# Where the second residual of a gated cross-attention block is formed: from GpSimd and a held tile to one scaled, shifted copy on ScalarE

## The chip, the cores and the metric

The kernel runs on one core of one Trainium2 chip. Its metric is the device time of one execution in microseconds, the median of several runs. A core has TensorE (PE, with its weight loads as PEld), VectorE (DVE), ScalarE (ACT), GpSimd (POOL) and SyncE (SP, which issues the DMAs here).

## What is computed

Two blocks in a row on x (2 x 512 tokens, width 1024). The first is cross-attention over 1024 keys with 32 heads of 128 and a bias and a mask; the second is a small memory lookup on the normalised tokens, with a gate per token. Cut to what matters:

```python
x = x + jnp.tanh(g_xattn[0]) * xattn(_layernorm(x), ctx, mask, bias, Wq, Wk, Wv, Wo)

def ffn(h, ...):                       # h = _layernorm(x), 1024 wide
    query = h @ Wq.T                   # 64 wide
    top_scores, top_idx = jax.lax.top_k(router_scores(query), 8)
    w = softmax(attn(query, aux_keys[top_idx]) + log_rel[top_idx])
    aux_out = (w @ aux_values[top_idx]) @ Wvd.T @ Wvu.T
    u = uncertainty(h)                 # var(h), and gelu(h @ Wu1.T + bu1) @ Wu2.T
    gate = jax.nn.sigmoid(gate_w1 * clipped(u) + gate_bias)
    gate = jnp.where(gate < 0.05, 0.0, gate)
    return h + gate[..., None] * aux_out

x = x + jnp.tanh(g_ffn[0]) * ffn(_layernorm(x), ...)
```

So the output is x + tanh(g) h + tanh(g) gate aux_out, with h = (x - mean) * rstd per token. The term x + tanh(g) h is the residual of the title.

## The kernel before, in words

The tokens are eight tiles of 128 (xs_n(0) to xs_n(7), 128 x 1024 each, xs0 and xs1_n in the profile). Attention runs head by head and leaves its transposed output in DRAM. Then come three sweeps over the 32 heads (`rest_tight`, one function per engine), each for the product with Wo of some of the tiles: sweep 0 for tiles 0 to 3, sweep 1 for tiles 4 and 5, sweep 2 for tiles 6 and 7 (SWEEP_TILES). In each head ScalarE rounds the weights of a head (`split_wo`, the high part), VectorE makes the low part from the difference, and TensorE multiplies (`sweep_head`, three passes per product).

The second block runs inside the sweeps, one unit (the tiles of one sweep) behind: unit 0 in sweep 1, unit 1 in sweep 2, unit 2 in the tail, when no sweep is left beside it. A unit's steps: VectorE takes mean and variance (`stats_n`, `rstd_n`) and writes h to a slot of hs_n (`normal_n`); TensorE transposes h (`turn_n`), ScalarE and VectorE copy its high and low part to hT (`take_n`); TensorE makes the query (`query_n`) and 256 hidden units in two halves (`units_n(unit, 0, c)` and `units_n(unit, 1, c)`, eight chunks c each); then the scores against 256 slots for each tile (`slots_n`), copied by ScalarE, from which VectorE picks the top 8 (`pick_n`). ScalarE does gelu (`gelu_n`), TensorE the small product behind it (`learned_n`), ScalarE the sigmoid as a tanh (`sig_n`) and the exponentials of the picks (`weigh_n`). These are transposed (`turn_n(PROB_AT[unit])`), multiplied with the values (`mix`), and copied as a high and a low part (`mix_high`, `mix_low`). `memory(j)` multiplies the mix with Wvu for the half tile j (tile j // 2, columns (j % 2) * 512 on). VectorE turns the gate and the sum of exponentials into one coefficient per token (`gate_n`, `coef_n`, for EARLY = tiles 0 to 5 and LATE = tiles 6, 7). The output half tile is then coefficient times the product plus the residual.

The order is written out by hand: each engine has its own list of calls, and semaphores with constant targets tie them. Who does what with the residual and the output before:

- GpSimd, `rest_tight`: when the transposes of a tile's h are done, it multiplies h by tanh(g) in place (L966) and adds it to x (L968); sum_step counts these.
- Tiles 0, 1, 2 (BY_POOL): ScalarE multiplies the product by the coefficient into hs_n (`scale_n`, scaled), GpSimd adds it to x (L971, pool_out).
- Tiles 3 to 7: VectorE evicts the product in one instruction (`memory_n`, L1615, out_done).
- SyncE stores the tiles in the order 0, 3, 1, 4, 2, 5, 6, 7.

TensorE reuses two pairs of accumulators (turn_ps and the halves of score_ps) for the products `memory(j)`, so each product waits until the one two places back in its pair is read. The wait and the table of accumulators stand in `n_out` and `memory`; OUT_ORDER sets the order of the products.

## Time and profile before

| | us |
|---|---|
| median of 3 runs | 1280.07 (1279.67 to 1284.48) |
| the profiled execution | 1280.75 |
| its span | 1278.9 |
| TensorE busy | 1215.6 (95%) |
| VectorE busy | 825.2 (65%) |
| ScalarE busy | 586.4 (46%) |
| GpSimd busy | 187.6 (15%) |

The span runs from the first to the last event on the core; some 1.9 us lie around it. Times such as 1263.77 are microseconds from the span's start. TensorE's busy share says little by itself, since matmuls are pipelined. What an idle engine waited for is in brackets at a row's end.

### The profile page before, as it was taken

Reading aid. Unit: us, or ns where it says so; the run is one execution under the profiler, and the core shown is the slowest. Engines: PE = TensorE matmul, PEld = TensorE weight load, DVE = VectorE, ACT = ScalarE, POOL = GpSimd, SP = SyncE. Lnnn points to the kernel's source line nnn. Section 1 sums busy time; section 2 is a strip of 40 time slices with the busy share of each in tenths; the row PEclk is TensorE's granted clock in tenths of the full one; section 3 lists DMA queues with packets and bytes.
Section 4 is the critical chain, followed back from the end, with each engine's and each line's share of the span. In section 5 each row is a group of like instructions: output and inputs, shape, how many; then the busy total and the mean of one; then the engine's idle time right before and its main releaser. Section 6 shows DMA issues by size and latency. Waiting matters only on the chain.

```text
span 1278.9 us, 19525 instructions
## 1 busy us (share of the span) xinstructions
PE 1215.6 (95%) x6463; PEld 1058.0 (83%) x6463; DVE 825.2 (65%) x1873; ACT 586.4 (46%) x1220; POOL 187.6 (15%) x283
## 2 busy tenths in 40 slices
PE   2799999999999999999999999799999999999986
PEld 2689889899899898898898898688888787788864
DVE  6777777777777777777777777522222664565465
ACT  2355555555555555555555555521111333453533
POOL 0112112112112112121121121000000051011022
PEclk9799999999999999999999999899999999999988
DMA  8244454454454453553553545665555576576613
GB/s 260 70 130 131 120 170 123 126 170 117 139 161 113 150 155 109 157 149 109 166 141 108 173 134 175 177 253 189 192 192 196 197 268 213 189 237 221 239 66 134
DMA packets 195761, 208.45 MB, mean 163 GB/s; under 512 B 14594, under 2 KB 146692, under 8 KB 195524
## 3 DMA queue, kind: packets, MB, share of 16 engines
q1 hardware_dynamic: 195652, 207.12, 51.5%
q8 instruction: 53, 0.87, 0.3%
q14 instruction: 56, 0.46, 0.1%
HBM read 169.33 MB, written 37.75 MB: 162 GB/s over the span
## 4 chain that ended last, share of the span: by engine, by line
PE 90%; DVE 5%; ACT 2%; DMA 1%; issue 1%; DVEq 0%; SPq 0%; ACTq 0%
PE proj_ps L2207 27%; PE turn_ps L2350 10%; PE score_ps L2350 10%; PE turn_ps L1858 9%; PE proj_ps L1858 8%; PE proj_ps L2350 3%; PE turn_ps L1844 3%; PE score_ps L1844 3%; PE proj_ps L2392 2%; PE head_ps L2269 2%; PE out_ps L2269 2%; PE out_ps L2350 2%; PE head_ps L2350 2%; PE score_ps L2243 1%; PE proj_ps L2328 1%
## 5 line engine op out<-in xcount | busy, mean ns | idle before, releaser
L1031 DVE TENSOR_TENSOR wo_n<-wo_in,wo_n 128x1024 fp32r<-128x1024 f32 x96 | 126.6, 1320 | 219.6 <-ACT wo_n L2673 219.4
L945 POOL TENSOR_TENSOR bias_n<-bias_n,hide_n 128x160 f32<-128x160 f32 x256 | 136.9, 559 | 653.0 <-DMA bias_n<-in_fside_Bx32xSxS_dram 601.0
L2673 ACT ACTIVATE wo_n<-wo_in 128x1024 fp32r<-128x1024 f32 x96 | 101.7, 1059 | 255.5 <-PE out_ps L2350 139.6
L2207 PE MATMUL proj_ps<-xnT_p,wq 128*128 128x512 f32 x768 | 182.5, 393 | 1.4 <-DVE xnT_p L1031 1.4
L2207 PE MATMUL proj_ps<-xnT_p,wq_odd 128*128 128x512 f32 x768 | 181.3, 392 | 0.3 <-DVE wq_odd L1031 0.3
L2207 PEld LDWEIGHTS proj_ps<-xnT_p,wq 128*128 128x128 f32 x768 | 143.9, 189 | 31.3 <-DVE xnT_p L1031 1.8
L2207 PEld LDWEIGHTS proj_ps<-xnT_p,wq_odd 128*128 128x128 f32 x768 | 143.0, 188 | 29.9 <-DVE wq_odd L1031 0.6
L1858 PE MATMUL turn_ps<-ctxT_n,wv 128*128 128x320 f32 x768 | 163.8, 322 | 0.0
L2949 ACT ACTIVATE probs_n<-probs_n,row 128x160 f32<-128x160 f32 x256 | 109.5, 428 | 111.3 <-DVE row L1395 108.1
L2350 PE MATMUL turn_ps<-wo_n,oT_in 128*128 128x512 f32 x576 | 149.0, 394 | 0.0
L2350 PE MATMUL score_ps<-wo_n,oT_in 128*128 128x512 f32 x576 | 146.3, 390 | 0.0
L2673 ACT ACTIVATE qT_p<-proj_ps 128x512 fp32r<-128x512 f32 x64 | 38.3, 598 | 197.5 <-PE proj_ps L2207 197.5
L2350 PEld LDWEIGHTS score_ps<-wo_n,oT_in 128*128 128x128 f32 x576 | 108.1, 188 | 22.9
L2350 PEld LDWEIGHTS turn_ps<-wo_n,oT_in 128*128 128x128 f32 x576 | 106.3, 188 | 22.6 <-issue 1.3
L1858 PE MATMUL proj_ps<-ctxT_n,wk 128*128 128x320 f32 x768 | 119.5, 312 | 1.4 <-DVE ctxT_n L1031 1.4
L1858 PEld LDWEIGHTS proj_ps<-ctxT_n,wk 128*128 128x128 f32 x768 | 115.4, 190 | 1.6 <-DVE ctxT_n L1031 1.6
L1858 PEld LDWEIGHTS turn_ps<-ctxT_n,wv 128*128 128x128 f32 x768 | 114.2, 189 | 0.0
L1401 DVE TENSOR_TENSOR bias_n<-score_ps,bias_n 128x160 f32<-128x160 f32 x128 | 41.2, 322 | 71.6 <-PE score_ps L2244 63.3
L966 POOL TENSOR_SCALAR hs_n<-hs_n,scal 128x1024 f32<-128x1024 f32 x8 | 23.2, 2906 | 413.2 <-PE proj_ps L2328 413.2
L1032 DVE SCALAR_TENSOR_TENSOR qT_p<-proj_ps,qT_p 128x512 fp32r<-128x512 f32 x64 | 44.3, 692 | 52.9 <-ACT qT_p L2673 50.1
L1031 DVE TENSOR_TENSOR pT_n<-turn_ps,pT_n 64x512 fp32r<-64x512 f32 (+1 forms) x96 | 65.9, 686 | 1.5
L2673 ACT ACTIVATE pT_n<-turn_ps 64x512 fp32r<-64x512 f32 (+1 forms) x96 | 53.5, 591 | 1.2 <-PE turn_ps L1844 0.7
(252 smaller groups left out, 1863.1 us busy)
## 6 DMA issues: line engine op xcount, KB each, us to landing
wo_in<-in_L_xattn_Wo_dram SPq DMA_DIRECT2D x96, 512.0 KB, 4.0
oT_dram<-oT_n SPq DMA_DIRECT2D x64, 512.0 KB, 3.9
bias_n<-in_fside_Bx32xSxS_dram SPq DMA_DIRECT2D x256, 80.0 KB, 2.1
raw<-in_L_xattn_Wk_dram SPq DMA_DIRECT2D x32, 512.0 KB, 5.1
raw<-in_L_xattn_Wq_dram SPq DMA_DIRECT2D x32, 512.0 KB, 5.6
raw_v<-in_L_xattn_Wv_dram SPq DMA_DIRECT2D x32, 512.0 KB, 4.0
oT_in<-oT_dram SPq DMA_DIRECT2D x32, 512.0 KB, 4.0
oT_in<-oT_dram SPq DMA_DIRECT2D x64, 256.0 KB, 2.7
```

The lines of the kernel that those rows point to most:

```text
L945: nc.gpsimd.tensor_tensor(bias_n[:, n, :], bias_n[:, n, :], hide_n[:, n, :], ALU.add).then_inc(bias_masked, 1)
L1031: return V.tensor_tensor(dst, src, hi.bitcast(F32), ALU.subtract)
L1032: return V.scalar_tensor_tensor(out=dst, in0=src, scalar=scale, in1=hi.bitcast(F32), op0=ALU.mult, op1=ALU.subtract)
L1401: V.tensor_tensor(bias_n[:, t, :], SCORE_BANKS[t % 4][:, KW:2 * KW], bias_n[:, t, :], ALU.add).then_inc(low_added, 1)
L1844: last = pe.transpose(dst[:, n * P:n * P + rows], blk, ident[0:rows, 0:rows])
L1858: return pe.matmul(dst[:, 0:cols.stop - cols.start], w[m][:, a, c * DH:(c + 1) * DH], src[:, b, c, cols], start=(n == 0), stop=(n == 3 * N ...
L2207: return pe.matmul(dst[:, 0:cols.stop - cols.start], weights[:, a, c * DH:(c + 1) * DH], src[:, b, c, cols], start=(n == 0), stop=(n == 3 ...
L2269: mm = pe.matmul(PV_BANKS[n // 2][:, :], v_n[:, a, 3 * (n // 2), :], pT_n[:, n, h, :], start=(n == 0 and (a, h) == PASSES[0]), stop=(n == ...
L2350: mm = pe.matmul(ACC_ALL[j][:, :], oT_in[:, k % 4, t // 2, a, t % 2 * P:(t % 2 + 1) * P], wo[k % 3][:, b, n * BANK:(n + 1) * BANK], start= ...
L2392: mm = pe.matmul(N_UNITS[u][:, 0:cols.stop - cols.start], wuT[:, a, c, u * P:(u + 1) * P], hT[:, b, c, cols], start=(c == 0 and n == 0), s ...
L2673: return A.activation(dst, src, ACT.Copy, scale=scale)
L2949: A.activation(probs_tile(t), probs_tile(t), ACT.Exp, bias=negmax_p[:, t:t + 1], scale=-1.0, accum_out=rowsum_p[:, t:t + 1]).then_inc(exp_ ...
```

## The change

The residual is written as x * (1 + tanh(g) rstd) - mean * tanh(g) rstd. VectorE makes slope (GROW) and shift (MOVE) per token (`residual_n`, three small instructions per unit), ScalarE does the rest in place with one ACTIVATE of 128 x 1024 per tile: tiles 0 to 3 in heads 14 to 17 of sweep 1, tiles 4 and 5 in heads 9 and 10 of sweep 2, tiles 6 and 7 in the tail. GpSimd has no `rest_tight` left, ScalarE no `scale_n`. All sixteen half tiles are evicted by VectorE, in the order of the tiles, and stored in that order. The products are reordered, and the slots of the tail stand behind two unit chunks in place of four. The other two modes of the kernel, which this input doesn't take, stay as they are.

```diff
-        OUT_ORDER = (0, 1, 2, 3, 6, 7, 4, 5, 8, 9, 10, 11, 12, 13, 14, 15)
-        EARLY, LATE, BY_POOL = slice(0, 6), slice(6, 8), 3
+        EARLY, LATE = slice(0, 6), slice(6, 8)
...
-            return (turn_ps if j < 2 * BY_POOL or j in (12, 13) else score_half)[j % 2]
+            return (turn_ps if j < 2 or j // 2 % 2 else score_half)[j % 2]
...
-                for tile in (0, 3, 1, 4, 2, 5, 6, 7):
-                    if tile < BY_POOL:
-                        sp.wait_ge(pool_out, tile + 1)
-                    else:
-                        sp.wait_ge(out_done, 2 * (tile - BY_POOL) + 2)
+                for tile in range(T):
+                    sp.wait_ge(out_done, 2 * tile + 2)
                     sp.dma_start(out_t[:, tile, :], xs_n(tile)).then_inc(stored, DMA)
...
-            def rest_tight():
-                pool.wait_ge(gate_done, 3)
-                for tile in range(T):
-                    x1_tile, h_tile = xs_n(tile), hs_n[:, tile % QT, :]
-                    pool.wait_ge(turned, H_AT[tile] + 2)
-                    nc.gpsimd.tensor_scalar(h_tile, h_tile, scal[:, TG_F:TG_F + 1], None, ALU.mult).then_inc(sum_step, 1)
-                    pool.wait_ge(sum_step, 2 * tile + 1)
-                    nc.gpsimd.tensor_tensor(x1_tile, x1_tile, h_tile, ALU.add).then_inc(sum_step, 1)
-                for tile in range(BY_POOL):
-                    pool.wait_ge(scaled, 2 * tile + 2)
-                    nc.gpsimd.tensor_tensor(xs_n(tile), xs_n(tile), hs_n[:, tile % 2, :], ALU.add).then_inc(pool_out, 1)
...
+                def residual_n(unit):
+
+                    s = lambda i: token[:, i, unit_tokens(unit)]
+                    step(V.tensor_scalar(s(V3), s(RSTD), scal[:, TG_F:TG_F + 1], None, ALU.mult))
+                    step(V.tensor_scalar(s(GROW), s(V3), 1.0, None, ALU.add), wait=False)
+                    step(V.scalar_tensor_tensor(out=s(MOVE), in0=moments[:, unit_tokens(unit), 0], scalar=-1.0, in1=s(V3),
+                                                op0=ALU.mult, op1=ALU.mult), f"residual{unit}", wait=False)
...
                 for n in range(4):
                     take_n(H_AT[6] + n)
+                residual_n(2)
                 gate_n(EARLY, 0)
                 coef_n(EARLY, 0)
+                memory_n(0)
                 pick_n(6)
                 pick_n(7)
+                memory_n(1)
+                gate_n(LATE, 1)
+                memory_n(2)
                 memory_n(3)
-                gate_n(LATE, 1)
                 mix_low(2)
+                memory_n(4)
                 coef_n(LATE, 1)
-                for tile in (4, 5, 6, 7):
+                for tile in (5, 6, 7):
                     memory_n(tile)
...
                     if j < 2:
                         pe.wait_ge(acc_sb, 13 + j)
-                    elif j < 2 * BY_POOL:
-                        pe.wait_ge(scaled, j - 1)
-                    elif j < 8:
+                    elif j < 4:
+                        pe.wait_ge(out_done, j - 1)
+                    elif j < 6:
                         pe.wait_ge(slot_sb, T)
-                    elif j < 12:
-                        pe.wait_ge(out_done, j - 7)
-                    elif j < 14:
-                        pe.wait_ge(scaled, 2 * BY_POOL)
                     else:
-                        pe.wait_ge(out_done, j - 9)
+                        pe.wait_ge(out_done, j - 3)
...
-                def scale_n(tile):
...
+                def residual_n(tile):
+
+                    unit = [u for u in range(SWEEPS) if tile in SWEEP_TILES[u]][0]
+                    act.wait_ge(dve_step, F["mark"][f"residual{unit}"])
+                    A.activation(xs_n(tile), xs_n(tile), ACT.Identity, bias=token[:, MOVE, tile:tile + 1],
+                                 scale=token[:, GROW, tile:tile + 1]).then_inc(residual_done, 1)
```

How the change moves instructions in the tail, on TensorE, from the unit products of the last two tiles to the small product behind gelu. Line numbers are those of the kernel before and of the changed one; L2450 (L2445) is `memory`, L2408 (L2407) `slots_n`, L2392 (L2391) `units_n`. Before:

```order
L2392 MATMUL proj_ps<-hT,wuT 128x256 [waits turned_lo]
L2392 MATMUL proj_ps<-hT,wuT 128x256 x11
L2408 MATMUL score_ps<-slots,queryT 128x512 [waits acc_sb,act_step] x2
L2392 MATMUL proj_ps<-hT,wuT 128x256 x12
L2392 MATMUL proj_ps<-hT,wuT 128x256 [waits turned_lo]
L2392 MATMUL proj_ps<-hT,wuT 128x256 x23
L1849 MATMUL out_ps<-wu_115,gelu 128x1 [waits act_step,gelu_done]
```

The same place in the changed kernel:

```order
L2391 MATMUL proj_ps<-hT,wuT 128x256 [waits turned_lo]
L2391 MATMUL proj_ps<-hT,wuT 128x256 x5
L2407 MATMUL score_ps<-slots,queryT 128x512 [waits acc_sb,act_step] x2
L2391 MATMUL proj_ps<-hT,wuT 128x256 x18
L2445 MATMUL turn_ps<-wvuT_n,mix_n 128x512 [waits out_done,mix_lo]
L2445 MATMUL turn_ps<-wvuT_n,mix_n 128x512
L2445 MATMUL turn_ps<-wvuT_n,mix_n 128x512 [waits out_done,mix_lo]
L2445 MATMUL turn_ps<-wvuT_n,mix_n 128x512
L2391 MATMUL proj_ps<-hT,wuT 128x256 [waits turned_lo]
L2391 MATMUL proj_ps<-hT,wuT 128x256 x23
L1848 MATMUL out_ps<-wu_115,gelu 128x1 [waits act_step,gelu_done]
```

The slots moved up past six unit products, and the four products of tile 1 now stand ahead of the second half of the units, behind a wait for the eviction of tile 0. Likewise the four products of tile 4 now stand between the transposed probabilities and `mix`.

VectorE, from the end of the late gate to the first late tile. L1615 (L1605) is `memory_n`, L1031 (L1013) `mix_low`, L1602 to L1608 (L1592 to L1598) `coef_n`. Before:

```order
L1597 TENSOR_SCALAR token<-token,scal 128x2 [waits dve_step]
L1031 TENSOR_TENSOR mix_n<-head_ps,mix_n 64x256 [waits mix_hi]
L1602 RECIPROCAL token<-token 128x2 [waits prob_done]
L1604 TENSOR_SCALAR token<-token 128x2 [waits act_step,dve_step]
L1605 TENSOR_SCALAR token<-token 128x2 [waits dve_step]
L1606 TENSOR_TENSOR token<-token 128x2 [waits dve_step]
L1607 TENSOR_TENSOR token<-token 128x2 [waits dve_step]
L1608 TENSOR_SCALAR token<-token,scal 128x2 [waits dve_step]
L1615 SCALAR_TENSOR_TENSOR xs_n<-score_ps,token,xs_n 128x512 [waits aux_ps,sum_step,dve_step]
```

The same place in the changed kernel:

```order
L1587 TENSOR_SCALAR token<-token,scal 128x2 [waits dve_step]
L1605 SCALAR_TENSOR_TENSOR xs_116<-score_ps,token,xs_116 128x512 [waits aux_ps,residual_done] x2
L1605 SCALAR_TENSOR_TENSOR xs_116<-turn_ps,token,xs_116 128x512 [waits aux_ps,residual_done] x2
L1013 TENSOR_TENSOR mix_n<-head_ps,mix_n 64x256 [waits mix_hi]
L1605 SCALAR_TENSOR_TENSOR xs_n<-score_ps,token,xs_n 128x512 [waits aux_ps,residual_done] x2
L1592 RECIPROCAL token<-token 128x2 [waits prob_done]
L1594 TENSOR_SCALAR token<-token 128x2 [waits act_step,dve_step]
L1595 TENSOR_SCALAR token<-token 128x2 [waits dve_step]
L1596 TENSOR_TENSOR token<-token 128x2 [waits dve_step]
L1597 TENSOR_TENSOR token<-token 128x2 [waits dve_step]
L1598 TENSOR_SCALAR token<-token,scal 128x2 [waits dve_step]
L1605 SCALAR_TENSOR_TENSOR xs_n<-turn_ps,token,xs_n 128x512 [waits aux_ps,residual_done,dve_step]
```

Tiles 2 and 3 are evicted ahead of the low part of the mix, and tile 4 ahead of the late coefficients. ScalarE in the tail, from the early gate to the last gelu, before:

```order
L3110 ACTIVATE token<-token 128x6 [waits dve_step]
L2673 ACTIVATE queryT<-head_ps 64x256 [waits slot_ps,query_ps]
L2673 ACTIVATE hs_n<-turn_ps,token 128x512 [waits aux_ps,sum_step,dve_step]
L2673 ACTIVATE hs_n<-turn_ps,token 128x512 [waits aux_ps]
L2673 ACTIVATE scores<-score_ps 128x512 [waits dve_step,slot_ps] x2
L3087 ACT_TABLE_LOAD [waits learned_ps]
L3087 ACTIVATE gelu<-proj_ps,bu 128x256 [waits unit_ps]
L3087 ACTIVATE gelu<-proj_ps,bu 128x256 [waits learned_ps,unit_ps]
```

and in the changed kernel:

```order
L3109 ACTIVATE token<-token 128x6 [waits dve_step]
L3115 ACTIVATE xs_n<-xs_n,token 128x1024 [waits dve_step]
L2672 ACTIVATE queryT<-head_ps 64x256 [waits slot_ps,query_ps]
L2672 ACTIVATE scores<-score_ps 128x512 [waits dve_step,slot_ps] x2
L3115 ACTIVATE xs_n<-xs_n,token 128x1024 [waits dve_step]
L3086 ACT_TABLE_LOAD [waits learned_ps]
L3086 ACTIVATE gelu<-proj_ps,bu 128x256 [waits unit_ps]
L3086 ACTIVATE gelu<-proj_ps,bu 128x256 [waits learned_ps,unit_ps]
```

The residuals of tiles 6 and 7 stand around the query and the scores, the second one ahead of the gelu table; the scaled copies are gone, and no table load is added.

## Rows read from the trace of the kernel before

**Rows 1.** The page's chain that ended last: share of the span by engine.

```profile
PE 90%; DVE 5%; ACT 2%; DMA 1%; issue 1%; DVEq 0%; SPq 0%; ACTq 0%
```

**Rows 2.** The same chain in order of time, 1180 to 1279: start us, us, what.

```profile
1200.45 0.86 PE head_ps L1849 x4
...
1247.28 1.71 PE proj_ps L2392 x12
...
1250.71 4.33 PE proj_ps L2392 x36
...
1261.10 1.78 PE head_ps L1849 x4
...
1267.62 0.93 PE turn_ps L2450 x4
```

**Rows 3.** Instructions in order of time, sweeps 1 and 2: start us, us, engine, line.

```profile
1056.90 1.06 ACT L2673 ACTIVATE wo_n<-wo_in 128x1024 fp32r<-128x1024 f32 x1 [1.66 <-DMA wo_in<-in_L_xattn_Wo_dram]
1057.02 2.40 POOL L968 TENSOR_TENSOR xs<-xs,hs_n 128x1024 f32<-128x1024 f32 x1
...
1057.94 1.52 PE L2350 MATMUL score_ps<-wo_n,oT_in 128*128 128x512 f32 x6
1058.00 2.52 DVE L1031 TENSOR_TENSOR wo_n<-wo_in,wo_n 128x1024 fp32r<-128x1024 f32 x1 [1.11 <-ACT wo_n L2673]
...
1060.44 0.68 DVE L1031 TENSOR_TENSOR hT<-proj_ps,hT 128x512 fp32r<-128x512 f32 x1
...
1061.17 0.96 PE L2392 MATMUL proj_ps<-hT,wuT 128*128 128x512 f32 x3 [1.71 <-DVE hT L1031]
...
1067.43 1.23 DVE L1031 TENSOR_TENSOR wo_n<-wo_in,wo_n 128x1024 fp32r<-128x1024 f32 x1 [4.05 <-ACT wo_n L2673]
...
1162.74 1.06 ACT L2673 ACTIVATE wo_n<-wo_in 128x1024 fp32r<-128x1024 f32 x1 [3.09 <-PE score_ps L2350]
```

**Rows 4.** Instructions in order of time, the tail.

```profile
1248.80 0.23 DVE L1608 TENSOR_SCALAR token<-token,scal 128x6 f32<-128x6 f32 x1
...
1259.26 1.24 ACT L2673 ACTIVATE hs_n<-turn_ps,token 128x512 f32<-128x512 f32 x2
...
1259.45 0.63 PE L2328 MATMUL proj_ps<-ident,prob 128*128 128x128 f32 x4 [0.88 <-issue]
...
1260.40 0.65 ACT L2673 ACTIVATE probT<-proj_ps 128x256 f32<-128x256 f32 x2
...
1263.34 0.43 DVE L1031 TENSOR_TENSOR mix_n<-head_ps,mix_n 64x256 fp32r<-64x256 f32 x1
...
1264.80 0.23 DVE L1608 TENSOR_SCALAR token<-token,scal 128x2 f32<-128x2 f32 x1
...
1265.36 1.41 DVE L1615 SCALAR_TENSOR_TENSOR xs_n<-score_ps,token,xs_n 128x512 f32<-128x512 f32 x2 [0.34 <-PE score_ps L2450]
...
1269.72 1.40 DVE L1615 SCALAR_TENSOR_TENSOR xs_n<-score_ps,token,xs_n 128x512 f32<-128x512 f32 x2
```

**Rows 5.** VectorE's costliest group, 1241.5 to 1249: busy us, mean ns.

```profile
L1604 DVE TENSOR_SCALAR token<-token 128x6 f32<-128x6 f32 x1 | 2.1, 2109 | 0.3 <-ACT token L3110 0.3
```

**Rows 6.** Single lines, the tail: durations in ns, min/median/max.

```profile
L2673 ACT ACTIVATE hs_n<-turn_ps,token x6: 667/684/688, 1249.1 to 1264.6; 128x512 f32<-128x512 f32 x6
L2673 ACT ACTIVATE hT<-proj_ps x4: 591/598/598, 1237.1 to 1240.5; 128x512 fp32r<-128x512 f32 x4
...
L1559 DVE TENSOR_SCALAR hs_n<-xs_n,moments,token x2: 806/806/807, 1235.5 to 1236.2; 128x1024 f32<-128x1024 f32 x2
```

**Rows 7.** One microsecond of the tail: engines' busy us, PEclk, DMA share, GB/s.

```profile
1261.00:1262.00 1.00, 0.90 (x3) 0.78 (x4) 1.00 (x1) 0.05 (x1) 1.00 (x1) 0.72 0.80 324
```

**Rows 8.** The first and the last store, and a microsecond between: us to landing; GB/s.

```profile
out_dram<-xs SPq DMA_DIRECT2D x1, 512.0 KB, 2.6
...
out_dram<-xs_n SPq DMA_DIRECT2D x1, 512.0 KB, 5.0
...
1269.00:1270.00 1.00, 0.47 (x3) 0.04 (x1) 1.00 (x3) 0.00 (x0) 0.00 (x0) 1.00 1.03 401
```

More of the change, by code:

```diff
@@ L201, in program @@
     moments = at("moments", place(0.0625), [P, T, 2])
-    token = at("token", place(0.5), [P, 14, T])
-    (STD, R0, V1, V2, V3, RSTD, VAR1, LOGVAR, NORM, SIG, U, GATE, COEF, TOTAL) = range(14)
+    token = at("token", place(0.5), [P, 16, T])
+    (STD, R0, V1, V2, V3, RSTD, VAR1, LOGVAR, NORM, SIG, U, GATE, COEF, TOTAL, GROW, MOVE) = range(16)
     seen = at("seen", place(0.25), [P, B, NG])
@@ L399, in program @@
         F_LOADS = {"x": QT, "small": 8, "rows": 2, "wvu_twice": 2}
-        scaled = sem("scaled")
-        pool_out = sem("pool_out")
+        residual_done = sem("residual_done")
         norm_done = sem("norm_done")
@@ L987, in _ @@
                 attend_tight()
-                rest_tight()
             with pool.Else():
@@ L1612, in memory_n @@
                         j, cols = 2 * tile + n, slice(n * BANK, (n + 1) * BANK)
-                        dve.wait_ge(sum_step, 2 * tile + 2)
-                        dve.wait_ge(aux_ps, OUT_ORDER.index(j) + 1)
+                        dve.wait_ge(residual_done, tile + 1)
+                        dve.wait_ge(aux_ps, j + 1)
                         V.scalar_tensor_tensor(out=xs_n(tile)[:, cols], in0=n_out(j)[:, :], scalar=token[:, COEF, tile:tile + 1],
@@ L2501, in rest_tight @@
                         sweep_head(k, (t,))
-                for j in OUT_ORDER[0:2]:
+                for j in range(2):
                     memory(j)
@@ L2508, in rest_tight @@
                     query_n(2, c)
-                for c in range(4):
+                for c in range(2):
                     units_n(2, 0, c)
@@ L2512, in rest_tight @@
                 slots_n(7)
-                for c in range(4, NC):
+                for c in range(2, NC):
                     units_n(2, 0, c)
+                for j in range(2, 4):
+                    memory(j)
                 for c in range(NC):
@@ L2517, in rest_tight @@
                 learned_n(2)
-                for j in OUT_ORDER[2:6]:
+                for j in range(4, 8):
                     memory(j)
@@ L2521, in rest_tight @@
                     turn_n(PROB_AT[2] + n)
+                for j in range(8, 10):
+                    memory(j)
                 mix(2)
-                for j in OUT_ORDER[6:]:
+                for j in range(10, 2 * T):
                     memory(j)
```

24 lines of the change are left out of this document (11 added, 13 removed).

## The prediction

> **What bounds the kernel now.** I read the chain of work that ended last first. TensorE has 90% of it [rows 1], so an edit on the other engines is worth something only where TensorE waits for them, or after its last product. The change touches three stretches: sweeps 1 and 2 over the heads, and the tail from 1228 us, where the last two tiles of tokens go alone through the whole block. The chain in order of time [rows 2] shows that tail as one string: units and slots, gelu, exp, mix, then the products with Wvu. Next I read the instructions in order of time. In the sweeps TensorE has one gap of note, 1.71 us at 1061.17 [rows 3]; in the tail the rows to watch are those between the exponentials and the last store [rows 4]. Then the durations of the forms that the change adds [rows 5, 6], the granted clock at the mix [rows 7], and how long the stores take to land [rows 8].
>
> **What it removes on GpSimd.** Sixteen instructions on whole tiles in and after the sweeps (an addition takes 2.40 us [rows 3]), and three additions in the tail, go away. They cost nothing where only GpSimd is busy; they cost something where VectorE runs beside them. The split of a weight takes VectorE 2.52 us beside the addition at 1057.02, and 1.23 us where GpSimd is idle [rows 3]. TensorE waits at 1061.17 for the last transposed piece of the first four tiles, whose low part VectorE makes at 1060.44, right behind that slow split. With 1.23 in place of 2.52 us the split ends at 59.2, the low part at 59.8, and TensorE goes on at 59.9; it was done with its own work at 59.46. So 0.4 us of the gap stay, and **1.3 us** go. The copy on ScalarE that comes before the split had waited for a load of Wo, and its time is taken as it was. In sweep 2 GpSimd slows VectorE too, but TensorE has no gap there: nothing.
>
> **What it adds in the sweeps.** Six of the eight residual copies on ScalarE. Their form is not in the trace. A copy of 128x1024 from SBUF takes 1.06 us [rows 3]; a scale taken per token adds 684 - 598 = 0.09 us to a 128x512 copy [rows 6], and here there are two such operands: 1.23 us. The bounds are 1.06 and 2 x 0.68 = 1.37 us (two half tiles by the scaled copy). They stand behind the split of a weight in heads where ScalarE then idles for 3.09 us and more [rows 3]: nothing. Without that cover each would cost its 1.23 us once. The three small vector instructions for slope and shift (0.2 us each, as the steps of 0.23 us and less in [rows 4]) stand behind the last normalised tile, where GpSimd's slowing of 0.4 us and more per instruction has gone: nothing.
>
> On ScalarE: The Trainium skill, page "ScalarE: Activation LUTs", section "Rules for kernel authors", says that adding and multiplying belong on VectorE rather than ScalarE. The row for VectorE agrees: 0.81 us for a 128x1024 tensor_scalar [rows 6]. By that rule the eight copies would be 8 x 0.42 = 3.4 us dearer than they need be, and the sum would be 3.4 us worse if they lay on the path; I take them as covered.
>
> **The tail, up to the exponentials.** TensorE runs without a break from the query product to the last unit product, 52 products and slots until 1255.04 [rows 2]. The new order moves six unit products behind the slots, so the scores start 0.9 us earlier. That serves VectorE's picks, which were not late. It also sets the four products of tile 1 (half tiles 2 and 3) ahead of the last 24 unit products. Four such products take 0.93 us [rows 2]: the last gelu, the sigmoid, the table load and the exponentials all move by **+0.9 us**. They wait for VectorE's eviction of tile 0, which needs the coefficients. Those ended at 1249.0, with single steps of up to 2.11 us beside GpSimd in place of 0.2 [rows 4, 5]; without it they end near 1245.3, even with three new small steps, and TensorE comes to the product at about 1252.1. Even with the old delays the eviction would end at 1250.5. ScalarE has the residual of tile 6 done by 1245.5, before the query arrives at 1247.3, and that of tile 7 by 51.8; the gelu table is then in at 53.1, and the last gelu is needed at 55.9. Nothing.
>
> **From the exponentials to the mix.** Before, ScalarE scaled a tile for GpSimd (1.24 us) between the exponentials and the transposed probabilities, so that its copies ended at 1261.06, a microsecond after TensorE's transposes [rows 4]. That goes: copies could end at 60.5. But four products (tile 4) now stand between the transposes and the mix: 60.08 + 0.9 = 60.98 in the old clock time, so **-0.1 us**. The mix itself took 1.78 us, at the half clock (1.2 GHz): the granted clock fell between 1261 and 1262 [rows 7], when TensorE's work of the last 2.5 us had been the 0.63 us of transposes [rows 4]. With the four products in front it has worked without a break since its transposes, and the pause before those is about 1 us. At full clock the same product took 0.86 us in a sweep [rows 2]. I take **-0.9 us**; the other end is 0.
>
> **From the mix to the last eviction.** Before: low part of the mix over at 1263.77, six steps to the late coefficients until 65.03, eight evictions from 65.36 to 1271.12 [rows 4]: 7.35 us. After: two evictions of tile 4, which needs none of the late coefficients, the same six steps (1.26 us), six evictions. At 0.68 us each (2.72 for four in a row) that is 8 x 0.68 + 1.26 = 6.75 us, since the wait of 0.3 us for the product goes. TensorE has each product ready in time: that of tile 6 needs only the first evictions of tile 4, the last one those of tile 5. **-0.6 us.** The last eviction then ends at 1271.12 + 0.9 - 0.1 - 0.9 - 0.6 = 1270.4. VectorE has six more evictions in the tail (4.1 us) for the three tiles that GpSimd added. Tile 0 lies before the picks, tile 1 after them, tiles 2 and 3 after the second gate, ending near 1261.9; the mix reaches VectorE at 1263.2. Covered, with 1.3 us to spare.
>
> **The stores.** Five stores of 512 KB became due between 1266.8 and 1271.1, the first and the last end of a late tile's evictions [rows 4]. The queue then moved 401 GB/s at full share; 512 KB at that rate is 1.31 us, so 6.6 us of transfers fell into 4.3 us. The last landed after 5.0 us, where one alone lands after 2.6 us [rows 8]. In the new order a store is issued per two evictions, at 65.0, 67.7, 69.0 and 70.4, so each finds the queue all but empty. I take 2.9 us for the last (between 2.6 and 5.0, near the first): **-2.1 us**. What follows the landing (2.8 us to the end of the span) stays.
>
> **Sum.** -1.3 + 0.9 - 0.1 - 0.9 - 0.6 - 2.1 = -4.1 us against the profiled execution's own 1280.75 us (span 1278.9): 1276.7. The median of the runs is 1280.07, 0.7 us below that execution, so **1276.0 us**. That is -0.3%, and a measurement of this kernel tells about 0.5% (6.4 us) from no change.
>
> **Rivals.**
> - The clock falls at the mix all the same: the pauses around the exponentials are still there. The mix keeps its 1.78 us: 1276.9. For it: it fell there before; against it: the products in front.
> - The gap in sweep 1 stays, because the load of Wo sets it and not VectorE (ScalarE's copy before it did wait for a load): 1277.3.
> - The stores land no sooner, as a store is slow for a reason other than the four ahead of it: 1276.0 + 2.1 = 1278.1.
> - ScalarE is late: the two residuals in the tail (2.46 us) lie on the path, since the gelu table waits behind that of tile 7. It decides if that table is in later than 1255.4, 2.3 us later than I have it: 1278.5. This is where the section of the Trainium skill named above would show.
> - **Slower than before:** VectorE becomes the bound of the tail. Its six added evictions (4.1 us) and three small steps (0.6 us) were done by GpSimd and ScalarE beside it. If tiles 2 and 3 are still being evicted when the mix arrives, they push everything behind; it decides from 1263.2 on, 1.3 us after my estimate. With all of it on the path the time is 1276.0 + 4.7 = 1280.7.
> - Something larger comes loose, such as the loads that wait for VectorE's splits in sweep 1: the last 0.4 us of the gap and 1 to 2 us more, 1274.3.
>
> **Chances.** The forecast 0.46, the clock 0.24, the gap 0.10, the stores 0.05, ScalarE 0.05, VectorE 0.05, something larger 0.05. The range is 1273.9 to 1279.4: it holds all but the last-but-one case with the bounds of the terms (landing 2.6 us, gap fully closed, copies of 1.37 us) and a shift of 1 to 2 us between medians, as the runs of before spread from 1279.67 to 1284.48. Faster by over 0.5% (below 1273.7) needs the last case and a lucky median: 0.07. Slower by over 0.5% (above 1286.5) has no mechanism here but a disturbed median: 0.03. Within 0.5%: 0.90.
>
> **What would show it.** Right: TensorE's gap at 1061 down to about 0.4 us; all of VectorE's splits at 1.23 us; the last gelu 0.9 us later against the sweep's end; a mix of 0.9 us at clock 1.00; evictions that begin with tile 4 right behind the low part of the mix; the last store landing in about 2.9 us. Wrong: a wait of TensorE for an eviction ahead of the last unit products; a gelu table that loads after 1255; VectorE still on tile 3 when the mix arrives; a last landing of 4 us or more.

## The result and the profile after

| | before | after |
|---|---|---|
| median of 7 runs each, same chip | 1281.41 (1279.67 to 1284.48) | 1278.05 (1274.05 to 1280.97) |
| ratio of the runs | | 0.9966, 95% interval 0.9951 to 0.9982 |
| a second series (29 and 12 runs) | 1280.71 | 1277.03; 0.9976, 0.9963 to 0.9988 |
| the profiled execution, its span | 1280.75, 1278.9 | 1280.97, 1279.1 |

The change is worth about 0.3%, within the 0.5% that was called no change. The profiled execution of the changed kernel is the slowest of its seven, as long as that of before. So the spans of the two can't be compared, only stretches of them. The trace was already 2.7 us late ahead of the first changed instruction: the first product of the values with Wvd starts at 1027.4 in it and at 1024.6 before, and nothing of the change lies ahead of that. I cut at three marks that both kernels have: that product; VectorE's first eviction of the last two tiles' product with Wo; the last eviction of a memory product. Between them lie the **sweeps** and the **tail**.

| us | sweeps | tail: start to end of last gelu | gelu to transposes | transposes to last eviction | whole tail | last eviction to end of span |
|---|---|---|---|---|---|---|
| before, two profiles | 203.3, 203.3 | 27.6, 27.9 | 3.9, 3.9 | 11.7, 11.7 | 43.2, 43.5 | 7.8, 8.1 |
| after, two profiles | 202.3, 202.1 | 27.9, 28.2 | 3.9, 3.9 | 10.0, 10.0 | 41.8, 42.1 | 7.7, 7.8 |

(The second profile of each is one of the experiments below.) The first term of the prediction is the gap in sweep 1. The engines there, instructions in order of time, to be read against [rows 3]:

```profile
1057.70 1.06 ACT L2672 ACTIVATE wo_n<-wo_in 128x1024 fp32r<-128x1024 f32 x1 [6.17 <-DMA wo_in<-in_L_xattn_Wo_dram]
...
1058.79 1.23 DVE L1013 TENSOR_TENSOR wo_n<-wo_in,wo_n 128x1024 fp32r<-128x1024 f32 x1 [5.89 <-ACT wo_n L2672]
...
1060.16 1.62 PE L2349 MATMUL turn_ps<-wo_n,oT_in 128*128 128x512 f32 x6 [0.68 <-DVE wo_n L1013]
```

The split takes 1.23 us in place of 2.52, and TensorE no longer waits for the low part of h. A wait of 0.68 us is left, and it is another one: for the split of a weight. VectorE could split it only behind ScalarE's copy, and that copy had waited 6.17 us for the load. The chain that ended last runs through the same load, in order of time:

```profile
1047.69 9.98 DMA wo_in<-in_L_xattn_Wo_dram
1060.16 1.62 PE turn_ps L2349 x6
```

All 96 splits of Wo are now at 1.23 us, and the residual copies took what was forecast (a line's instructions, ns min/median/max; and the copies' group, busy us and mean ns):

```profile
L1013 DVE TENSOR_TENSOR wo_n<-wo_in,wo_n x96: 1215/1226/1227, 823.9 to 1226.0; 128x1024 fp32r<-128x1024 f32 x96
```

```profile
L3115 ACT ACTIVATE xs_n<-xs_n,token 128x1024 f32<-128x1024 f32 x4 | 4.9, 1232 | 0.0
```

The tail of the changed kernel from the last gelu on, to be read against [rows 4]:

```profile
1257.05 0.47 ACT L3086 ACTIVATE gelu<-proj_ps,bu 128x256 f32<-128x256 f32 x1 [2.45 <-PE proj_ps L2391]
...
1261.43 0.63 PE L2327 MATMUL proj_ps<-ident,prob 128*128 128x128 f32 x4 [0.86 <-issue]
1261.56 1.40 DVE L1605 SCALAR_TENSOR_TENSOR xs<-turn_ps,token,xs 128x512 f32<-128x512 f32 x2
...
1262.82 1.03 PE L1848 MATMUL head_ps<-probT,values_twice 128*128 128x256 f32 x4
...
1264.30 0.43 DVE L1013 TENSOR_TENSOR mix_n<-head_ps,mix_n 64x256 fp32r<-64x256 f32 x1 [1.34 <-ACT mix_n L2672]
1264.76 1.41 DVE L1605 SCALAR_TENSOR_TENSOR xs_n<-score_ps,token,xs_n 128x512 f32<-128x512 f32 x2
...
1267.34 1.41 DVE L1605 SCALAR_TENSOR_TENSOR xs_n<-turn_ps,token,xs_n 128x512 f32<-128x512 f32 x2
...
1269.99 1.40 DVE L1605 SCALAR_TENSOR_TENSOR xs_n<-turn_ps,token,xs_n 128x512 f32<-128x512 f32 x2
```

VectorE has tile 3 evicted at 1262.96 and then waits 1.34 us for the mix. The mix takes 1.03 us. Behind its low part VectorE has no gap until the end: eight evictions and the six steps in 6.66 us. The granted clock at the mix (engine's busy us, PEclk, DMA share, GB/s):

```profile
1262.00:1264.00 2.00, 2.00 (x11) 1.00 0.73 295
```

It is 1.00, that is 2.4 GHz; one microsecond at the mix of before had 0.72 [rows 7], and the microsecond behind that 0.50. And the last store, us from issue to landing:

```profile
out_dram<-xs_n SPq DMA_DIRECT2D x1, 512.0 KB, 4.7
```

with two microseconds behind its issue (PEclk, DMA share, GB/s):

```profile
1272.00:1273.00 1.00, 0.50 0.56 217
1273.00:1274.00 1.00, 0.50 0.98 393
```

It lands after 4.7 us, not 2.9. The last three stores were issued 1.3 us apart (1268.78, 1270.10, 1271.41) and landed after 3.8, 4.3 and 4.7 us, so their landings lie 1.8 and 1.7 us apart. Why they drain more slowly than they are issued, with the engines behind the queue half idle for a microsecond in between (DMA share 0.56), isn't shown.

### The profile page after: what moved, and what is told of

Same layout as the page of the kernel before. It is cut to its first block, busy times and chain, and to the rows that moved or that the text cites. A ratio compares the mean times of both kernels' runs of the same rounds, so it can differ in the third digit from the quotient of the medians.

```text
span 1279.1 us, 19526 instructions
## 1 busy us (share of the span) xinstructions
PE 1218.3 (95%) x6463; PEld 1058.7 (83%) x6463; DVE 815.3 (64%) x1888; ACT 591.5 (46%) x1222; POOL 137.5 (11%) x264
## 4 chain that ended last, share of the span: by engine, by line
PE 91%; DVE 5%; issue 1%; DMA 1%; ACT 1%; DVEq 0%; SPq 0%; ACTq 0%
PE proj_ps L2206 27%; PE turn_ps L2349 10%; PE score_ps L2349 10%; PE turn_ps L1857 9%; PE proj_ps L1857 8%; PE proj_ps L2349 3%; PE score_ps L1843 3%; PE turn_ps L1843 3%; PE proj_ps L2391 2%; PE head_ps L2268 2%; PE out_ps L2268 2%; PE out_ps L2349 2%; PE head_ps L2349 2%; PE score_ps L2242 1%; PE proj_ps L2327 1%
## 5 line engine op out<-in xcount | busy, mean ns | idle before, releaser
L1013 DVE TENSOR_TENSOR wo_n<-wo_in,wo_n 128x1024 fp32r<-128x1024 f32 x96 | 117.6, 1225 | 226.9 <-ACT wo_n L2672 226.4
L1013 DVE TENSOR_TENSOR pT_n<-turn_ps,pT_n 64x512 fp32r<-64x512 f32 (+1 forms) x96 | 65.9, 686 | 1.8 <-ACT pT_n L2672 0.4
L1396 DVE TENSOR_TENSOR probs_n<-probs_n,row 128x512 f32<-128x512 f32 x64 | 50.8, 794 | 0.0
```

The source lines that it names most:

```text
L1013: return V.tensor_tensor(dst, src, hi.bitcast(F32), ALU.subtract)
L1396: V.tensor_tensor(p_b, p_b, shares.to_broadcast((P, QT, P)), ALU.mult).then_inc(norm_done, 1)
```

## Experiments

The kernels of a series ran on one chip, beside runs of the kernel before; ratios are to those. Series 1 (before 1280.40, 33 runs) splits the change.

**The residual alone.** The kernel before with the slope, the shift and the ScalarE copies, but with its own order of products and GpSimd's three output additions:

```diff
                 for tile in range(T):
-                    pool.wait_ge(turned, H_AT[tile] + 2)
-                    nc.gpsimd.tensor_scalar(h_tile, h_tile, scal[:, TG_F:TG_F + 1], None, ALU.mult).then_inc(sum_step, 1)
-                    nc.gpsimd.tensor_tensor(x1_tile, x1_tile, h_tile, ALU.add).then_inc(sum_step, 1)
...
+                residual_n(6)
                 query_n(2)
                 scale_n(0)
                 slots_n(6)
                 slots_n(7)
+                residual_n(7)
```

> The kernel before with the residual on ScalarE alone; GpSimd still adds three output tiles, and orders and stores are the old ones. Two stretches are compared. Sweeps: from the first values product (out_ps<-wvdT, 1024.61 before, 1027.36 after the change) to VectorE's first eviction of the tail (1227.93 and 1229.63): 203.3 before, 202.3 after. Tail: from there to the end of the last eviction: 43.2 and 41.8. Theory (each part has its own share): sweeps 202.3, tail 43.2 as before or 0.1 to 0.3 less; in all 1.0 to 1.3 us faster than before, ratio 0.999. Rival (freeing GpSimd is the whole gain and the new order only comes with it): sweeps 202.3 and tail 41.8, ratio 0.9966.

Measured: 1281.23, ratio 1.0000 (0.9987 to 1.0014). The sweeps took 202.1 us, so their 1.1 us come with the residual. The tail took 45.8, 2.3 to 2.6 us more than before. The rows, instructions in order of time:

```profile
1259.32 1.13 PE L1857 MATMUL head_ps<-probT,values_twice 128*128 128x256 f32 x4 [1.02 <-ACT probT L2681]
...
1262.98 2.34 POOL L966 TENSOR_TENSOR xs<-xs,hs_n 128x1024 f32<-128x1024 f32 x1 [1.82 <-ACT hs_n L2681]
1263.00 2.34 DVE L1611 TENSOR_SCALAR token<-token,scal 128x2 f32<-128x2 f32 x1
1265.38 1.41 DVE L1618 SCALAR_TENSOR_TENSOR xs_n<-score_ps,token,xs_n 128x512 f32<-128x512 f32 x2
1266.28 2.04 PE L2458 MATMUL score_ps<-wvuT_n,mix_n 128*128 128x512 f32 x4 [4.00 <-DVE xs_n L1618]
```

A step of VectorE on two values per partition, 0.2 us elsewhere, begins 0.02 us after GpSimd's addition and lasts exactly as long as it. It is the last step of the late coefficients, so everything stands behind it. TensorE waits 4.00 us, and its next products take 2.04 us for four, at a granted clock of 0.50, where they take 1.07 at full clock. In the kernel before, the same addition came just behind these steps, which ended at 1265.03:

```profile
1265.39 2.38 POOL L971 TENSOR_TENSOR xs<-xs,hs_n 128x1024 f32<-128x1024 f32 x1 [2.47 <-ACT hs_n L2673]
```

The order of the products is the same in both kernels. What differs is the mix: 1.78 us there, 1.13 here, at a clock of 1.00. GpSimd's addition waits for a copy that ScalarE scales from the product behind the mix, so it begins 3.7 us after the start of the mix in place of 4.3, while the last step of the coefficients stands 3.7 us after it in both. An earlier addition, on the gate's steps, held VectorE for 2.3 us in both kernels; behind the slow mix that cost nothing, here it makes the low part of the mix late by 0.6 us. So in the old order the 0.65 us that the mix gains are lost again, and 3.2 us more: from the transposes to the last eviction it is 14.9 us in place of 11.7. The residual without the rest of the change shows no gain in the runs. The Trainium skill, page "SBUF — State Buffer", section "Who interferes with whom", says that a VectorE instruction in one of its two-port modes, which a tensor_scalar can enter, does not share with GpSimd: whichever of the two starts first keeps the port pair for the whole instruction, and the other waits it out. By that rule, the trace agrees: 2.34 beside 2.34.

**GpSimd busy for nothing.** The changed kernel, with GpSimd still multiplying each tile of h and adding it into a buffer that nobody reads. VectorE again waits for that addition before it writes a new h into the slot, as in the kernel before. The part on GpSimd:

```diff
+            def rest_tight():
...
+                    nc.gpsimd.tensor_scalar(h_tile, h_tile, scal[:, TG_F:TG_F + 1], None, ALU.mult).then_inc(sum_step, 1)
+                    nc.gpsimd.tensor_tensor(shadow[:, :], h_tile, h_tile, ALU.add).then_inc(sum_step, 1)
```

> The changed kernel, and GpSimd again does a multiplication and an addition of a whole tile per tile of h, at the old places, into a tile that nobody reads. Theory (the gap at 1061 came from VectorE being slowed by GpSimd): weight splits of VectorE at 2.0 us mean in those heads, TensorE's wait for hT back at 1.0 us or more, sweeps 203.0 to 203.5; the coefficients of the early tiles 2 to 3 us later in the tail, but the tail stays 41.8, since TensorE comes to tile 1's product well after; 1.0 us slower than the changed kernel, ratio to before 0.9975. Rival (the load of Wo sets the gap): splits slow, sweeps 202.3 all the same. Second rival (the freed VectorE is what makes the tail short): tail 42.5 or more.

Measured: 1281.86, ratio 1.0014 (1.0002 to 1.0027); sweeps 203.3, tail 44.2. The sweeps are as long as before, to 0.1 us, so their whole gain is GpSimd's silence. The gap is back, behind a slow split:

```profile
1060.34 2.24 DVE L1024 TENSOR_TENSOR wo_n<-wo_in,wo_n 128x1024 fp32r<-128x1024 f32 x1 [0.88 <-ACT wo_n L2683]
...
1063.23 0.96 PE L2402 MATMUL proj_ps<-hT,wuT 128*128 128x512 f32 x3 [1.14 <-DVE hT L1024]
```

The forecast of an unchanged tail was wrong: the changed kernel's is 41.8 to 42.8. The early gate and what stands behind it, in order of time:

```profile
1248.43 1.74 DVE L1598 TENSOR_SCALAR token<-token,scal 128x6 f32<-128x6 f32 x1
...
1250.32 1.22 ACT L3126 ACTIVATE xs_n<-xs_n,token 128x1024 f32<-128x1024 f32 x1
...
1251.45 0.36 ACT L2683 ACTIVATE queryT<-head_ps 64x256 f32<-64x256 f32 x1
...
1251.87 1.98 PE L2418 MATMUL score_ps<-slots,queryT 65*128 65x512 f32 x4 [2.35 <-ACT queryT L2683]
```

The steps of the early gate are held up, so ScalarE's gate is late, so the residual of tile 6 that stands behind the gate on ScalarE is late, and so is the copy of the query behind that. The changed kernel needs an idle GpSimd; its order on ScalarE has put the query behind the gate and 1.22 us of residual.

**Tile 1 behind the units.** The four products of tile 1 go back behind the small product:

```diff
-                for j in range(2, 4):
-                    memory(j)
...
-                for j in range(4, 8):
+                for j in range(2, 8):
                     memory(j)
```

> The changed kernel with the four products of tile 1 moved from ahead of the last 24 unit products to behind the small product after gelu, where TensorE waited 0.86 us for the exponentials. Theory (they stand on the path and cost 0.9 us there): the last gelu comes 0.93 us earlier against the start of the tail (26.5 in place of 27.4 us after it), the tail is 40.9 to 41.1 in place of 41.8, 0.8 us faster than the changed kernel. Rival (VectorE, which now evicts tile 1 after the small product, becomes the bound ahead of the mix's low part): gelu earlier, tail 41.6 to 42.2.

Measured: 1276.29, ratio 0.9959 (0.9943 to 0.9975), not to be told from the changed kernel. In its profile the query product fell on the half clock throughout (5.38 us), as in two of the profiles of series 2. Against those the last gelu ends 0.8 us sooner (28.1 against 28.9), and the stretch from the transposes to the low part of the mix is 4.7 in place of 3.3 us. The row ahead of the mix:

```profile
1261.90 1.36 PE L2445 MATMUL score_ps<-wvuT_n,mix_n 128*128 128x512 f32 x4 [0.94 <-DVE xs L1605]
```

VectorE, with tile 1's eviction pushed behind the small product, evicts tile 2 later, and the products of tile 4, which stand ahead of the mix, wait for that. A gain of 0.8 and a loss of 1.4: the tail is 43.4 us, more than the theory (40.9 to 41.1) and than the rival (41.6 to 42.2). So the 0.9 us that the four products cost in the changed kernel buy something: they keep VectorE off the path. With the mix ahead of tile 4's products as well, this wait would not stand before the mix; that pair was not tested.

**Mix first.** The mix straight behind the transposes, tile 4 after it:

```diff
-                for j in range(8, 10):
-                    memory(j)
                 mix(2)
-                for j in range(10, 2 * T):
+                for j in range(8, 2 * T):
                     memory(j)
```

> The changed kernel with the mix ahead of tile 4's four products. Theory A (those products only delay the mix, the clock is held by shorter pauses): the mix starts 0.45 us earlier, clock 1.00, tail 41.3. Theory B, that of the forecast (the products in front keep the clock up): without them TensorE pauses a second time, for ScalarE's copies, the granted clock falls to 0.5 at the mix, which takes 1.78 us in place of 0.88: tail 42.2.

Measured: 1276.35, ratio 0.9963 (0.9946 to 0.9980), again not to be told from the changed kernel; tail 41.6, 0.2 less than the changed kernel with the same query product. The mix took 1.13 us at clock 1.00 with no products in front of it, though behind a pause of only 0.53 us. So those products are not needed to hold the clock. In the residual alone, too, there are none in front, and TensorE does what it did in the kernel before (a pause, 0.63 us of transposes, a pause of 1.02 us): there the mix also had 1.00. The kernel before fell to 0.5 there in both of its profiles. So one and the same order had both levels, and what tells them apart is left open; that the changed order had 1.00 in every profile is no proof that the order is the reason.

Series 2 (before 1280.71, 29 runs) is about the stores, with the changed kernel once more as its yardstick.

**A lone last store.** The stores of tiles 4, 5 and 6 are left out, so that the output lacks these tiles:

```diff
-                for tile in range(T):
+                for tile in (0, 1, 2, 3, 7):
```

> The changed kernel without the stores of tiles 4, 5 and 6 (these three tiles are not written), so that the store of tile 7 finds a queue that has been empty for some 9 us. In the changed kernel it landed 4.7 us after its issue, although each of the stores ahead was spaced by 1.3 us. Theory (what is left of the stores ahead, at a rate that equals the spacing): it lands in 2.6 to 2.8 us, and the span ends about 2 us sooner after the last eviction (5.7 in place of 7.7 us). Rival (the last store of a program is slow by itself, its last packets or its issue of 0.84 us): 4.2 to 4.7 us again. The stretches before the last eviction keep their lengths, 202.2 and 41.8 us, but for up to 0.9 us from the clock's phase.

Measured: 1277.38 in one run; its last store (us from issue to landing):

```profile
out_dram<-xs_n SPq DMA_DIRECT2D x1, 512.0 KB, 2.6
```

From the last eviction to the end of the span it is 5.6 us in place of 7.7. The theory holds: the 2 us are what earlier stores leave behind, and the last store is not slow by itself. The error of the forecast was to call the queue "all but empty": a store each 1.3 us is as much as the engines move in 1.3 us at the best rate [rows 8], so nothing could be caught up, and the measured landings even fell behind.

**Half stores, and another queue.** Tiles 5 to 7 stored in halves as each is evicted; and the last tile's store issued by ScalarE:

```diff
+                for j in range(10, 2 * T):
+                    tile, cols = j // 2, slice(j % 2 * BANK, (j % 2 + 1) * BANK)
+                    sp.wait_ge(out_done, j + 1)
+                    sp.dma_start(out_t[:, tile, cols], xs_n(tile)[:, cols]).then_inc(stored, DMA)
```

> The changed kernel with tiles 5, 6 and 7 stored in half tiles, each as soon as its eviction is done (256 KB in place of 512 KB, six stores in place of three). Theory (the landing grows with what is queued and with the store's own size): the last half lands in 2.8 to 3.6 us in place of 4.7, the time falls by 1.1 to 1.9 us against the changed kernel. Rival (a landing is set by the issue of six stores or by descriptors of 2 KB in place of 4 KB, as many packets as before or more): 4.5 us or more, no gain or up to 1 us slower.

```diff
+                act.wait_ge(out_done, 2 * T)
+                A.dma_start(out_t[:, T - 1, :], xs_n(T - 1)).then_inc(stored, DMA)
```

> The changed kernel with the last tile's store issued by ScalarE, on a queue of its own, the other seven by SyncE as before. The DMA engines behind both queues are the same. Theory (leftover packets of the stores ahead hold up the engines): 4.2 to 4.7 us to the landing, no change within 0.5 us. Rival (the order within one queue, or the 0.84 us of SyncE's issue, holds it up): 2.6 to 3.8 us, 1 to 2 us faster.

Measured: half stores 1277.89, ratio 0.9978 (0.9963 to 0.9992), the last half landing in 3.7 us; from the last eviction to the end 7.3 us, a gain of 0.4 where 1.1 to 1.9 were expected, and none in the median. ScalarE's queue: 1276.38, ratio 0.9967 (0.9952 to 0.9982), which can't be told from the changed kernel's (0.9963 to 0.9988, below), and in its profile the store took longer, not less:

```profile
out_dram<-xs_n ACTq DMA_DIRECT2D x1, 512.0 KB, 6.1
```

Here a second queue did not get past the leftovers; why it was slower than the first is not shown. The Trainium skill, page "DMA: Bandwidth & Descriptors", section "Issuing engines are not separate DMA queues", says that DMAs end up on the same 16 engines whoever issues them; the trace agrees so far as it shows no saving.

**The changed kernel again.**

> The changed kernel once more, unchanged, as the yardstick for the other three on the same chip. Its ratio to the kernel before should fall in the interval found (0.9951 to 0.9982). In its profile the stretch of sweeps should take 202.2 us (that term is not luck) and the tail 41.8 us if the query product falls on the same clock, up to 42.6 us if the clock rises later; the last store should land 4.0 to 4.7 us after its issue. If the lower stretch of clock in the tail is what made the 0.8 us there, the part from the query product to the gelu is the one that differs, and the part from the gelu to the last eviction stays at 14.3 us.

Measured: 1277.03, ratio 0.9976 (0.9963 to 0.9988). Sweeps 202.1, tail 42.1, last landing 4.8 us (0.1 over the forecast), and from the start of the last gelu to the last eviction 14.3 us, as expected (13.9 from its end, the column of the table). The changed order has by now five profiles up to its last eviction (two of it, three that differ only in the stores). From the tail's start to the end of the last gelu they take 27.9, 28.2, 28.2, 28.9 and 28.9 us; from there on all five agree within 0.05 us.

Series 3 (before 1279.94, 13 runs) takes up that microsecond.

**TensorE kept busy.** 40 products that nobody reads, into unused columns of an accumulator, where TensorE waits in the tail:

```diff
+                def spare(n):
+                    for _ in range(n):
+                        pe.matmul(N_MISC[:, 256:512], wuT[:, HI, 0, 0:P], wuT[:, HI, 0, 0:256], start=True, stop=True)
...
+                spare(26)
                 logvar_sum()
-                for n in range(4):
-                    turn_n(H_AT[6] + n)
+                turn_n(H_AT[6])
+                turn_n(H_AT[6] + 1)
+                spare(4)
+                turn_n(H_AT[6] + 2)
+                turn_n(H_AT[6] + 3)
+                spare(10)
```

> The changed kernel with 40 spare products in the tail whose result nobody reads: 26 while TensorE waits for the last normalisation, 4 between the two pairs of transposes of hs_n, 10 ahead of the query product. Five profiles of the changed kernel differ by a microsecond in the tail (41.8 to 42.8 us), all of it ahead of the last gelu (27.9 to 28.9 us after the tail's start), where the query product took 4.5 to 5.4 us at or near the half clock; the parts behind the gelu are alike to 0.05 us in all of them. Theory (the clock that falls while TensorE waits there, and the moment at which it comes back, make that difference): with the spare products the granted clock stays at 1.00, the query product takes 2.7 us, the last gelu ends 25.3 to 25.9 us after the tail's start, the tail takes 39.2 to 39.8 us, and the time falls by 2 to 3 us against the changed kernel. Rival (the clock falls all the same, or VectorE's picks become the bound): tail 41 us or more, no change within 0.5 us.

Measured: **1274.04** in five runs, ratio 0.9952 (0.9936 to 0.9967). The changed kernel did not run in this series, and this interval just overlaps its own (0.9963 to 0.9988). The profiles are clearer: the last gelu ends 25.2 us after the start and the tail takes 39.2, where five profiles of the changed kernel have 41.8 to 42.8; these are the lower ends of what the theory gave, to 0.1 us. The granted clock ahead of and during the query product, first in the second profile of the changed kernel, then here (busy us, PEclk, DMA share, GB/s):

```profile
1236.00:1240.00 4.00, 2.59 (x13) 0.50 0.01 4
1240.00:1242.00 2.00, 2.00 (x12) 0.50 0.00 0
```

```profile
1232.00:1236.00 4.00, 3.14 (x23) 1.00 0.00 2
1236.00:1238.00 2.00, 1.77 (x16) 1.00 0.00 0
1238.00:1240.00 2.00, 2.00 (x20) 1.00 0.00 0
```

and the query product in each:

```profile
1238.31 4.88 PE L2381 MATMUL head_ps<-hT,wqT 128*64 128x256 f32 x24 [1.41 <-DVE hT L1013]
```

```profile
1237.46 2.96 PE L2381 MATMUL head_ps<-hT,wqT 128*64 128x256 f32 x24 [0.23 <-DVE hT L1013]
```

Mostly at 1.2 GHz that product costs 1.9 us more than at 2.4, wholly at 1.2 GHz (5.38 us) 2.4 us more, and it is on the path. The clock fell after TensorE had waited for VectorE's normalisation; with the spare products in those waits it stays at 2.4 GHz.

**The candidate**, with mix first and half stores as well:

> The candidate: the spare products, the mix straight behind the transposes, and tiles 5 to 7 stored in half tiles. Mix first was worth 0.16 us of the tail at the same clock, half stores 0.4 us behind the last eviction. Theory (the three add up): tail 39.0 to 39.6 us, last eviction to the end of the span 7.4 us, 1273.5 to 1274.5 us, ratio 0.994 to 0.995 to the kernel before. Rival (with TensorE faster VectorE sets the tail, and only the stores' 0.4 us are left): 1276 to 1277 us.

Measured: 1274.44, ratio 0.9955 (0.9941 to 0.9970); tail 39.0, but 8.6 us from the last eviction to the end of the span. The half stores give nothing here. In time the two can't be told apart; the spare products alone are the simpler kernel.

**The kernel before again.**

> The kernel before once more, for a second profile. Theory (the changed parts are the change's, the part ahead of the last gelu is the clock's): the sweeps take 203.3 us again, the part from the last gelu's end to the transposes 3.9 us, from the transposes to the low part of the mix 4.3 us, from there to the last eviction 7.35 us, each within 0.1 us; the part ahead of the gelu's end may be anything from 26.8 to 27.8 us, and the last store lands 4.5 to 5.0 us after its issue. Rival (these parts vary as much as the rest): any of them off by 0.5 us or more.

Measured, in one run (1280.30): sweeps 203.3; gelu to transposes 3.9; transposes to the low part of the mix 4.5 (the mix took 1.98 in place of 1.78 us, with the clock at 0.5), from there to the last eviction 7.2: single parts are off by 0.2, more than the 0.1 I allowed, but together they are 11.7 us both times. The last gelu ended at 27.9, the last store landed after 5.3 us, both a little over what I gave.

**The kernel before, kept busy.** The same 40 spare products in the kernel before, in a fourth series on another chip (before 1280.98, 17 runs):

> The kernel before with the same 40 spare products in its tail: against kept_busy (tail 39.16 us, last gelu 25.24 us after the tail's start, ratio 0.9952) it shows what the change is worth when both have the clock at 1.00 up to the gelu. Theory (the change's own parts are fixed sizes, and the rest was the clock): the last gelu 24.2 to 24.7 us after the start (0.5 to 1.0 us sooner than in kept_busy), 3.9 us to the transposes, 11.5 to 11.8 us from there to the last eviction, so a tail of 39.7 to 40.3 us, sweeps of 203.3 us; ratio 0.997 to 0.998 to the kernel before. Rival (GpSimd's additions beside VectorE hold the coefficients or the picks up, so the faster TensorE finds them late): a tail over 41 us, ratio 0.999 or more.

Measured: 1279.81, ratio 0.9990 (0.9979 to 1.0001), tail 45.2. The theory fell, the rival won. The last gelu ends 2.1 to 2.4 us sooner than in the kernel before, but from the transposes to the last eviction it is 15.4 us in place of 11.7. The chain of waits at its end (start us, us, what):

```profile
1238.74 1.88 DVE token L1590
1243.79 2.09 DVE token L1604
1252.27 1.62 PE turn_ps L2454 x4
1256.38 2.22 DVE token L1590
1261.42 2.35 DVE token L1608
1264.69 2.05 PE score_ps L2454 x4
```

Four steps of VectorE on a few values per partition stand on the chain with 1.9 to 2.4 us each, every one of them beside an instruction of GpSimd's. The mix took 1.13 us at clock 1.00, and the last of the four is the step that the residual alone ran into: the two profiles of the old order with a fast mix have that collision, the two with a slow mix don't.

## Why the prediction was right, and where it was not

The time and the class came out as forecast (1276.0, in a range of 1273.9 to 1279.4; measured 1278.05 and 1277.03), but one of the six terms failed, the last landing, and half of the predicted gain with it. By its steps, in us, with the means of the two profiles of before and the five of after (two of after behind the last eviction):

| step | forecast | measured |
|---|---|---|
| gap in sweep 1 | -1.3 | -1.1 |
| four products of tile 1 ahead of the last units | +0.9 | +0.6 (27.8 to 28.4), with a spread of 1.0 from the clock; at a like query product +0.9 (27.0 to 27.9, residual alone against after) and +1.0 (27.9 to 28.9, before against half stores) |
| transposes to mix, mix at full clock | -0.1 - 0.9 | -1.1 (4.4 to 3.3); the mix itself 1.9 to 1.0 |
| mix to last eviction | -0.6 | -0.6 (7.3 to 6.7) |
| last landing | -2.1 | -0.2 (8.0 to 7.8 from last eviction to the end) |
| sum | -4.1 | -2.4 |

- **The gap**: right in place and nearly in size. What is left is not 0.4 us of the same wait but 0.68 us for a load of Wo, so the second rival was partly true: the load sets the rest.
- **ScalarE's copies** cost nothing in the changed kernel, as forecast; 1.23 us each was the estimate and the measure. The price shows where GpSimd is kept busy: there 1.22 us of residual stand ahead of the query on the path. The Trainium skill, page "ScalarE: Activation LUTs", section "Rules for kernel authors", puts adding and multiplying on VectorE; the trace agrees for one instruction (0.81 against 1.23 us), and only on such a path would that difference count.
- **The mix at full clock**: the size was right, the reason was not, so this term is luck. The two kernels without products in front had a clock of 1.00 as well; the cause is open. What the fast mix is worth does hang on the change: in the old order it only moves GpSimd's addition onto the coefficients.
- **Mix to last eviction**: right. The sum in the prediction is slightly off, since 8 x 0.68 + 1.26 is 6.70 and not 6.75; measured were 6.66. How much of it is the new order and how much GpSimd's silence was not tested apart, as no run has the old order without GpSimd's three additions.
- **VectorE as the bound**: not reached, by 1.3 us, as forecast. When tile 1 goes behind the units TensorE does wait for an eviction, 0.94 us ahead of the mix.
- **The last landing** is the step that failed: "each finds the queue all but empty". Forecast was a landing of 2.9 us and -2.1 us, measured 4.7 and 4.8 us after 5.0 and 5.3, and -0.2 us to the end of the span. Spaced stores that together fill the engines left nearly as much behind here as bunched ones. The rival "the stores land no sooner", given 0.05 and 1278.1 us, has the outcome that came, but not the cause: it took the store to be slow for a reason other than those ahead of it, and alone it lands in 2.6 us.
- Between the medians lie 3.4 and 3.7 us (the ratios of the runs say 0.34% and 0.24%). The profiles account for 2.4 us, or 0.19%, which lies in both intervals. The other microsecond is not explained; the query product alone moves a run by as much. So that the medians came out so near the forecast of -4.1 us, and nearer still to the rival's 1278.1, is in part luck.
- What the prediction didn't see is how its parts hang together. The first part of the change alone gives nothing (1.0000), and spare products in the kernel before give nothing clear of noise (0.9990), while in the changed kernel they shorten the tail by some 3 us. With GpSimd idle, an earlier TensorE really ends earlier.

## What to carry to other kernels

Look at the granted clock ahead of every product that stands alone behind a wait: here some 3 us of a tail came back for 40 products that nobody reads, once GpSimd was idle. Price a GpSimd instruction not only by what is slowed beside it, but by the shortest VectorE step on the path that it may hold up. And a queue whose stores come as fast as they drain is not an empty one: here the last store landed soon only where a pause of several microseconds lay before it.

## What was not expected of the hardware

- A VectorE step of 128x2, 0.2 us alone, took 2.34 us beside a GpSimd addition of 2.34 us, and three other steps, on 2 or 6 values per partition, 1.9 to 2.2.
- A store of 512 KB landed after 2.6 us alone and 4.7 us as the last of three issued 1.3 us apart; after 6.1 us when that last one came from a second queue.
- The same query product took 4.5 to 5.4 us in profiles of the changed order, and 3.0 with TensorE kept busy ahead of it.
